# Routed experts in pair and single units of 128-row chunks, in place of units of 256 rows

## The chip, the cores and the metric

The kernel runs on one core of a Trainium2 chip. The metric is device microseconds (us) of one execution. TensorE (PE) multiplies and transposes, VectorE (DVE) and ScalarE (ACT) work on rows and on TensorE's results, GpSimd (POOL) here does small arithmetic and issues the indirect DMAs, SyncE (SP) issues plain DMAs. The kernel before took 1461.92 us as the median of three runs (1458.82 to 1463.59).

## The reference

One decoder layer over x of shape (8, 256, 512), float32: x plus a retention block with its own feed-forward, plus a WKV block over a context, plus a mixture of experts. Only the last part changes:

```
logits = x @ gate_w.T;  scores = sigmoid(logits)              # 2048 tokens, 16 experts
_, topk_idx = top_k(scores + expert_bias, 4)
topk_w = scores[topk_idx] / sum(...)
routed = sum over experts e of combine[:, e] * ((silu(x @ wg[e].T) * (x @ wu[e].T)) @ wd[e].T)
out = x + routed + shared(x)                                   # H = 512, I = 256
```

So 2048 x 4 = 8192 token rows go to 16 experts, each row through 512 -> 2 x 256 -> 512. For the inputs of the reference the experts receive 1132, 991, 408, 186, 717, 412, 475, 153, 550, 59, 145, 916, 201, 244, 787 and 816 rows.

## The kernel before, in words

Attention (`attention_phase`) and then feed-forward, WKV and the shared expert (`ffn_wkv_phase`) come first. The shared expert's last groups of tokens are still being worked on while VectorE sorts the routed rows; `moe_phase` then runs the routed experts.

**Units.** A unit is 256 rows (UT) of one expert, in two halves of 128 (UR = 2). An expert with n rows takes ceil(n / 256) units. There are always RU = 47 units, which is enough for any split of the 8192 rows; those that no expert needs are worked through too, with rows that go to spare rows behind the output. A float32 product is made of three passes of split halves (PASSES), so a unit is on TensorE:

- `turn` (L2203): 8 transposes of 128x128, the gathered token rows into columns;
- `first_layer` (L2217): 48 matmuls with 256 columns, gate and up side;
- `down` (L2230): 12 matmuls with 512 columns, 6 for each half.

**Order.** Each engine has its own hand-written program, and semaphores join them. All of them run `slot(g)` for g = 0 to 46. On TensorE slot(g) is turn(g+2), first_layer(g+1), down(g). ScalarE's slot is `w2_first(g+1)`, `x_first(g+2)`, `w1_first(g+2)`, `gated(g+1)`, `hidden_first(g+1)`, `results(g)`; VectorE's is `w2_rest(g+1)`, `set_y_at(g)`, `x_rest(g+2)`, `set_x_at(g+4)`, `w1_rest(g+2)`, `set_w_at(g+4)`, `hidden(g+1)`, `hidden_rest(g+1)`. `slots` writes slots 0 and 1 out, puts 2 to 41 in a loop of four (RING) and writes the last five (TAIL) out.

**DMAs.** GpSimd's slot(g) issues two gathers of token rows for unit g+4 (L1873, 256 KB each), one gather of weights for unit g+4 (L1883) into one of four buffers, and then, when the stores of unit g-1 have landed and the results of unit g are made, two stores that add into the output (L1900, 256 KB each). The unit numbers are dealt so that unit n and unit n+4, which share a weight buffer, are neighbours of one expert as often as possible. Where they are of the same expert only 16 of the 128 weight rows (KEPT) are fetched, 192 KB; otherwise all of them, 1536 KB. VectorE's set_y_at(g) waits until the stores of unit g-2 have landed.

**Lists.** VectorE's `places()` works out, in small steps that each wait for the one before, how many units each expert has, the place of every row, and the expert of every unit. Between them it does the shared expert's steps (L839, L843, L849). `hots` then makes eight groups of one-hot tiles (L2050 to L2059), from which TensorE (L2246) makes the list of tokens and weights by place, 94 x 2 columns wide (LR = 94 halves). `lists()` turns it into integers, and the first gathers follow.

## Time and profile before

| what | value |
|---|---|
| median of three runs | 1461.92 us (1458.82 to 1463.59) |
| profiled execution | 1466.89 us |
| its span on the core | 1465.1 us |
| mean granted TensorE clock | 0.954 |
| PE, DVE, ACT, POOL busy | 91%, 65%, 44%, 46% |
| routed experts (first gather to the end) | about 998 to 1465 us |

The span is what the hardware profiler sees from the first to the last instruction; the time of that execution is 1.8 us longer. A line of the timeline has start, duration, engine, source line, operation, what it writes and reads, how often it stands there in a row, and in brackets how long the engine stood idle before it and what it waited for. "PE" lines are matmuls, "PEld" lines are weight loads that run beside them. TensorE's busy time adds up nearly gaplessly between 1006 and 1447 us.

### The profile page before, as it was taken

Reading aid. Unit: us, or ns where it says so; the run is one execution under the profiler, and the core shown is the slowest. Engines: PE = TensorE matmul, PEld = TensorE weight load, DVE = VectorE, ACT = ScalarE, POOL = GpSimd, SP = SyncE. Lnnn points to the kernel's source line nnn. Section 1 sums busy time; section 2 is a strip of 40 time slices with the busy share of each in tenths; the row PEclk is TensorE's granted clock in tenths of the full one; section 3 lists DMA queues with packets and bytes.
Section 4 is the critical chain, followed back from the end, with each engine's and each line's share of the span. In section 5 each row is a group of like instructions: output and inputs, shape, how many; then the busy total and the mean of one; then the engine's idle time right before and its main releaser. Section 6 shows DMA issues by size and latency. Waiting matters only on the chain.

```text
span 1465.1 us, 22616 instructions
## 1 busy us (share of the span) xinstructions
PE 1339.7 (91%) x8176; PEld 1165.7 (80%) x8176; DVE 948.1 (65%) x1402; ACT 645.0 (44%) x994; POOL 670.8 (46%) x483
## 2 busy tenths in 40 slices
PE   6999999998559999999999977977999999999994
PEld 5888888887447877877778866866999999999994
DVE  6445444453244748889889999885666666666662
ACT  4222221222054535645554532113666666666662
POOL 2323342233243534444434411014888877777873
PEclk9999999999677999999999978898999999999997
DMA  6000000000032323333232300243677687877784
GB/s 233 16 15 14 14 0 14 14 0 0 0 105 76 126 101 109 107 110 121 86 130 101 101 29 28 88 158 117 153 139 170 135 242 174 200 170 171 146 229 67
DMA packets 50250, 146.97 MB, mean 100 GB/s; under 512 B 10034, under 2 KB 10290, under 8 KB 46900
## 3 DMA queue, kind: packets, MB, share of 16 engines
q0 software_dynamic: 27824, 81.95, 24.1%
q1 hardware_dynamic: 22372, 64.30, 12.7%
q8 instruction: 34, 0.56, 0.2%
q14 instruction: 20, 0.16, 0.0%
HBM read 154.46 MB, written 33.03 MB: 128 GB/s over the span
## 4 chain that ended last, share of the span: by engine, by line
PE 46%; DVE 16%; issue 4%; DMA 3%; POOL 2%; ACT 1%; POOLq 0%; DVEq 0%; ACTq 0%
PE m_g_ps L2217 15%; PE k_g_ps L1534 9%; PE k_d_ps L1546 8%; PE m_d_ps L2230 7%; DVE k_bb_sb L1226 3%; PE turns_ps L2203 2%; DMA out<-m_y_rows_sb,m_y_at_sb 2%; PE turns_ps L1556 1%; PE k_d_ps L1629 1%; POOL m_x_rows_sb L1873 1%; DVE k_ek_sb L1256 1%; DVE k_aa_sb L1234 1%; ACT k_ek_sb L1073 1%; DVE k_ev_sb L1356 1%; DVE k_hidden_halves_sb L1372 1%
## 5 line engine op out<-in xcount | busy, mean ns | idle before, releaser
L2217 PE MATMUL m_g_ps<-m_xT_halves_sb,m_w_halves_sb 128*128 128x256 f32 x2256 | 283.0, 285 | 0.0
L2217 PEld LDWEIGHTS m_g_ps<-m_xT_halves_sb,m_w_halves_sb 128*128 128x128 f32 x2256 | 274.5, 192 | 0.2 <-issue 0.2
L1900 POOL DMA_INDIRECT out<-m_y_rows_sb,m_y_at_sb x94 | 181.0, 1926 | 65.2 <-issue 35.1
L1534 PE MATMUL k_g_ps<-k_cols_halves_sb,k_w_halves_sb 128*128 128x512 f32 x768 | 190.1, 405 | 6.9 <-DVE k_hidden_halves_sb L1372 5.5
L1546 PE MATMUL k_d_ps<-k_w_halves_sb,k_hidden_halves_sb 128*128 128x512 f32 x768 | 189.1, 400 | 0.0
L1534 PEld LDWEIGHTS k_g_ps<-k_cols_halves_sb,k_w_halves_sb 128*128 128x128 f32 x768 | 149.3, 196 | 40.9 <-issue 7.5
L1546 PEld LDWEIGHTS k_d_ps<-k_w_halves_sb,k_hidden_halves_sb 128*128 128x128 f32 x768 | 144.8, 192 | 32.6 <-issue 3.5
L531 PE MATMUL proj_ps<-attn_w_halves_sb,hT_halves_sb 128*128 128x512 f32 x576 | 142.8, 402 | 2.7 <-DVE hT_halves_sb L372 2.5
L966 POOL TENSOR_TENSOR k_w_halves_sb<-k_w_raw_sb,k_w_halves_sb 128x1024 fp32r<-128x1024 f32 x34 | 82.2, 2417 | 136.5 <-ACT k_w_halves_sb L1027 136.5
L2230 PE MATMUL m_d_ps<-m_w_halves_sb,m_hidden_halves_sb 128*128 128x512 f32 x564 | 136.8, 392 | 0.0
L1873 POOL DMA_INDIRECT m_x_rows_sb<-xn_rows,m_x_at_sb x94 | 102.7, 1092 | 72.8 <-DVE m_x_at_sb L2027 42.7
L531 PEld LDWEIGHTS proj_ps<-attn_w_halves_sb,hT_halves_sb 128*128 128x128 f32 x576 | 107.6, 190 | 29.3 <-DVE attn_w_halves_sb L473 2.9
L2230 PEld LDWEIGHTS m_d_ps<-m_w_halves_sb,m_hidden_halves_sb 128*128 128x128 f32 x564 | 103.0, 188 | 19.5
L220 POOL TENSOR_TENSOR qk_rows_sb<-rot_cos_sb,rot_sin_sb 128x512 f32<-128x512 f32 x32 | 40.9, 1278 | 161.8 <-DVE rot_sin_sb L386 161.8
L1986 DVE TENSOR_TENSOR m_w_halves_sb<-m_w_raw_sb,m_w_halves_sb 128x2048 fp32r<-128x2048 f32 x47 | 107.6, 2289 | 2.6 <-ACT m_w_halves_sb L1923 2.3
L1991 DVE TENSOR_TENSOR m_w_halves_sb<-m_w_raw_sb,m_w_halves_sb 128x1024 fp32r<-128x1024 f32 x47 | 57.6, 1225 | 79.4 <-ACT m_w_halves_sb L1929 79.4
L971 POOL TENSOR_TENSOR k_w_halves_sb<-k_w_raw_sb,k_w_halves_sb 128x1024 fp32r<-128x1024 f32 x33 | 84.5, 2560 | 32.1 <-ACT k_w_halves_sb L1033 32.1
L1923 ACT ACTIVATE m_w_halves_sb<-m_w_raw_sb 128x2048 fp32r<-128x2048 f32 x47 | 90.4, 1923 | 11.3 <-DMA m_w_raw_sb<-moe_w,m_w_at_sb 11.3
L1883 POOL DMA_INDIRECT m_w_raw_sb<-moe_w,m_w_at_sb x47 | 65.9, 1402 | 59.2 <-issue 58.9
L1949 ACT ACTIVATE m_hidden_halves_sb<-m_hidden_sb 128x512 fp32r<-128x512 f32 x47 | 29.7, 632 | 141.1 <-DVE m_hidden_sb L2007 141.1
L225 POOL TENSOR_TENSOR norm_small_sb<-norm_small_sb,minus_half_sb 128x32 f32<-128x32 f32 x8 | 43.5, 5440 | 87.0 <-DVE norm_small_sb L419 87.0
L1039 ACT ACTIVATE k_g_ps<-k_g_ps,k_fc_b_sb 128x512 f32<-128x512 f32 x64 | 42.3, 661 | 63.7 <-PE k_g_ps L1534 63.2
(264 smaller groups left out, 2382.3 us busy)
## 6 DMA issues: line engine op xcount, KB each, us to landing
k_w_raw_sb<-ffn_w SPq DMA_DIRECT2D x64, 512.0 KB, 3.6
xin_sb<-x SPq DMA_DIRECT2D x8, 512.0 KB, 3.5
k_x_sb<-x SPq DMA_DIRECT2D x8, 512.0 KB, 4.2
...
```

The lines of the kernel that those rows point to most:

```text
L531: last = pe.matmul(bank, hT[:, i, st, k, :], whl[:, j, w, k, :], start=(n == 0 and k == 0), stop=(n == 2 and k == KC - 1))
L966: pool.tensor_tensor(w1h[:, par, 1, :], raw1[:, :], w1h[:, par, 0, :].bitcast(F32), ALU.subtract).then_inc(w1_lo, 1)
L971: pool.tensor_tensor(w2h[:, par, 1, :], raw2[:, :], w2h[:, par, 0, :].bitcast(F32), ALU.subtract).then_inc(w2_lo, 1)
L1534: last = pe.matmul(gps[:, c, :], w1(par, x, k, c), cols[:, y, k, bass.ds(j * TB, TB)], start=(m == 0 and k == 0), stop=(m == 2 and k == KC ...
L1546: last = pe.matmul(dps[:, t, :], hh[:, par, x, c, t * P:(t + 1) * P], w2(par, y, c), start=(e == 0 and m == 0 and c == 0), stop=(e == FS - ...
L1873: pool.indirect_dma_start(xr[:, g.par, h, :], None, xn, bass.IndirectOffsetOnAxis(x_at[:, g.par, h:h + 1], 0))\
L1883: pool.indirect_dma_start(raw[g.ring][:, :], None, w_rows_of, bass.IndirectOffsetOnAxis(w_at[:, g.ring, :], 0), bounds_check=(NE + 1) * P ...
L1900: pool.indirect_dma_start(out, bass.IndirectOffsetOnAxis(y_at[:, g.par, h:h + 1], 0), y[:, g.par, h, :], None, compute_op=ALU.add)\
L1923: act.activation(w1h[:, g.par, 0, :], raw[g.ring][:, 0:W1], ACT.Copy).then_inc(w1_hi, 1)
L1986: dve.tensor_tensor(w1h[:, g.par, 1, :], raw[g.ring][:, 0:W1], w1h[:, g.par, 0, :].bitcast(F32), ALU.subtract).then_inc(w1_lo, 1)
L2217: last = pe.matmul(gps[:, g.par, part, c, :], w1h[:, g.par, i, w:w + P], xh[:, g.par, j, k, :], start=(m == 0 and k == 0), stop=(m == 2 an ...
L2230: last = pe.matmul(dps[:, h, :], hh[:, g.par, i, c, h * P:(h + 1) * P], w2h[:, g.par, j, c * D:(c + 1) * D], start=(m == 0 and c == 0), st ...
```

## The change

A unit may now be a pair of chunks (256 rows) or a single chunk (128 rows). An expert with c = ceil(n / 128) chunks gets floor(c / 2) pair units and, if c is odd, one single unit. There are 32 pair units (numbers 0 to 31) and 15 single units (32 to 46), 47 units as before, and 79 halves in place of 94. Pairs that find no room among the 32 spill into two single units. In a single unit there is one gather, 4 transposes, one split of the token columns, 6 down matmuls, one result and one store; hidden rows are worked on 128 wide. The first layer stays at 48 matmuls with 256 columns (the second half of them holds what an earlier unit left). The deal of unit numbers runs over the pairs alone; single units follow in falling order of expert. Weights are gathered by the same rule. With TAIL = 19 the loop covers slots 2 to 25, and slots 26 to 46 are written out.

The core of the diff:

```diff
-RU = (B * S * TOPK + NE * (UT - 1)) // UT
-LR = RU * UR
+LR = (B * S * TOPK + NE * (P - 1)) // P
+SINGLES = NE - 1
+PAIRS = (LR - SINGLES) // UR
+RU = PAIRS + SINGLES
...
+                self.tokens = slice(0, P if self.known and self.n >= PAIRS else UT)
+                self.rows = 1 if self.known and self.n >= PAIRS else UR
...
-        HEAD, TAIL = 2, 5
+        HEAD, TAIL = 2, SINGLES + RING
...
-                for h in range(UR):
-                    pool.wait_ge(y_made, UR * g.n + (h + 1)).then_inc(pool_passed, 1)
+                for h in range(g.rows):
+                    pool.wait_ge(y_made, g.rows_ahead() + (h + 1)).then_inc(pool_passed, 1)
...
-                act.activation(hh[:, g.par, 0, :, :], hid[:, :, :], ACT.Copy).then_inc(hid_hi, 1)
+                act.activation(hh[:, g.par, 0, :, g.tokens], hid[:, :, g.tokens], ACT.Copy).then_inc(hid_hi, 1)
...
             def turn(g):
-                for h in range(UR):
+                for h in range(g.rows):
...
             def down(g):
-                for h in range(UR):
+                for h in range(g.rows):
...
-    order = np.arange(RU) // RING + np.arange(RU) % RING * ((RU + RING - 1) // RING)
+    order = pair // RING + pair % RING * (PAIRS // RING)
```

Three places in the engines' programs follow. The first is VectorE in `places()`, where the units of each expert are counted; `m_units_over_sb` and `m_chunks_over_sb` say which units or chunks an expert reaches, `m_units_sb` counts them. Before:

```order
L2103 TENSOR_TENSOR m_units_over_sb<-m_counts_incl_sb,k_routing_consts_sb 128x128
L2106 TENSOR_REDUCE m_units_sb<-m_units_over_sb 128x16
L2107 SCALAR_TENSOR_TENSOR m_unit_ends_sb<-k_routing_ones_sb,m_units_sb 128x16
L2109 TENSOR_TENSOR m_first_place_sb<-m_unit_ends_sb,m_units_sb 128x16
L2110 TENSOR_SCALAR m_first_place_sb<-m_first_place_sb 128x16
L2111 TENSOR_TENSOR m_rank_sb<-m_rank_sb,m_first_place_sb 128x256
```

The same place now:

```order
L2124 TENSOR_TENSOR m_chunks_over_sb<-m_counts_incl_sb,k_routing_consts_sb 128x256
L2128 TENSOR_REDUCE m_units_sb<-m_chunks_over_sb 128x16
L2129 TENSOR_REDUCE m_odd_chunks_sb<-m_chunks_over_sb 128x16
...
L2134 SCALAR_TENSOR_TENSOR m_odd_ends_sb<-k_routing_ones_sb,m_odd_chunks_sb 128x16
L2136 TENSOR_TENSOR m_odd_chunks_sb<-m_odd_ends_sb,m_odd_chunks_sb 128x16
L2137 TENSOR_SCALAR m_odd_move_sb<-m_odd_chunks_sb 128x16
...
L2142 TENSOR_SCALAR m_units_sb<-m_units_sb 128x16
L2143 TENSOR_TENSOR m_picked_sb<-m_rank_sb,m_units_sb 128x256
L2146 TENSOR_TENSOR m_picked_sb<-m_picked_sb,m_odd_move_sb 128x256
L2149 TENSOR_TENSOR m_rank_sb<-m_rank_sb,m_first_place_sb 128x256
L2152 TENSOR_TENSOR m_rank_sb<-m_rank_sb,m_picked_sb 128x256
```

Six steps have become sixteen: seven new ones of 16 or fewer columns (one of them a reduction over 128) and three of 256, and the comparison is twice as wide.

The second is also VectorE, further on, where each unit's expert is found. Before:

```order
L2140 TENSOR_TENSOR m_experts_past_sb<-k_routing_consts_sb,m_unit_ends_sb 128x705
L2145 TENSOR_REDUCE m_unit_expert_sb<-m_experts_past_sb 128x47
L2146 TENSOR_SCALAR m_weight_rows_sb<-m_unit_expert_sb,k_routing_consts_sb 128x47
L2148 TENSOR_TENSOR m_weights_kept_sb<-m_unit_expert_sb 128x43
L2149 SCALAR_TENSOR_TENSOR m_weight_rows_sb<-m_weights_kept_sb,k_routing_consts_sb,m_weight_rows_sb 128x43
```

And now:

```order
L2179 TENSOR_TENSOR m_experts_past_sb<-k_routing_consts_sb,m_unit_ends_sb 128x752
L2183 TENSOR_REDUCE m_unit_expert_sb<-m_experts_past_sb 128x47
L2179 TENSOR_TENSOR m_odd_experts_past_sb<-k_routing_consts_sb,m_odd_ends_sb 128x240
L2183 TENSOR_REDUCE m_odd_expert_sb<-m_odd_experts_past_sb 128x15
L2185 SCALAR_TENSOR_TENSOR m_odd_expert_sb<-m_unit_expert_sb,m_odd_expert_sb 128x15
L2187 SCALAR_TENSOR_TENSOR m_unit_expert_sb<-m_unit_expert_sb 128x15
L2189 TENSOR_TENSOR m_unit_expert_sb<-m_unit_expert_sb,m_odd_expert_sb 128x15
L2190 TENSOR_SCALAR m_unit_expert_sb<-m_unit_expert_sb 128x47
L2191 TENSOR_SCALAR m_weight_rows_sb<-m_unit_expert_sb,k_routing_consts_sb 128x47
L2193 TENSOR_TENSOR m_weights_kept_sb<-m_unit_expert_sb 128x43
L2194 SCALAR_TENSOR_TENSOR m_weight_rows_sb<-m_weights_kept_sb,k_routing_consts_sb,m_weight_rows_sb 128x43
```

Six steps more stand there. In both places the shared expert's `k_hidden_halves_sb` step (L843 before, L846 now) follows behind them on VectorE.

The third is TensorE at the end of the program. Before, the last slots are:

```order
L2203 MATMUL turns_ps<-identity,m_x_rows_sb 128x128 x8
L2217 MATMUL m_g_ps<-m_xT_halves_sb,m_w_halves_sb 128x256 x48
L2230 MATMUL m_d_ps<-m_w_halves_sb,m_hidden_halves_sb 128x512 x12
L2217 MATMUL m_g_ps<-m_xT_halves_sb,m_w_halves_sb 128x256 x48
L2230 MATMUL m_d_ps<-m_w_halves_sb,m_hidden_halves_sb 128x512 x24
```

And now, where the first three rows are a slot that repeats:

```order
L2248 MATMUL turns_ps<-identity,m_x_rows_sb 128x128 x4
L2262 MATMUL m_g_ps<-m_xT_halves_sb,m_w_halves_sb 128x256 x48
L2275 MATMUL m_d_ps<-m_w_halves_sb,m_hidden_halves_sb 128x512 x6
L2262 MATMUL m_g_ps<-m_xT_halves_sb,m_w_halves_sb 128x256 x48
L2275 MATMUL m_d_ps<-m_w_halves_sb,m_hidden_halves_sb 128x512 x12
```

The first layer is as it was; the transposes and the down matmuls of a single unit are half as many.

## Rows read from the trace of the kernel before

**Rows 1.** Chain of work that ended last: start, us, engine, tile, line, count.

```profile
1013.35 0.87 PE turns_ps L2203 x8
...
1032.98 5.75 PE m_g_ps L2217 x48
1038.74 2.76 PE m_d_ps L2230 x12
```

**Rows 2.** Timeline, one slot and the next: start, us, engine, line.

```profile
1398.66 1.05 ACT L1929 ACTIVATE m_w_halves_sb<-m_w_raw_sb 128x1024 fp32r<-128x1024 f32 x1
...
1402.52 2.29 DVE L1986 TENSOR_TENSOR m_w_halves_sb<-m_w_raw_sb,m_w_halves_sb 128x2048 fp32r<-128x2048 f32 x1 [0.16 <-ACT m_w_halves_sb L1923]
...
1407.94 6.00 PE L2217 MATMUL m_g_ps<-m_xT_halves_sb,m_w_halves_sb 128*128 128x256 f32 x48
...
1417.32 6.00 PE L2217 MATMUL m_g_ps<-m_xT_halves_sb,m_w_halves_sb 128*128 128x256 f32 x48
```

**Rows 3.** Timeline of GpSimd, a slot that fetches all weight rows.

```profile
1399.94 1.91 POOL L1883 DMA_INDIRECT m_w_raw_sb<-moe_w,m_w_at_sb  x1 [0.30 <-issue]
...
1402.16 1.62 POOL L1900 DMA_INDIRECT out<-m_y_rows_sb,m_y_at_sb  x1 [0.31 <-issue]
...
1413.10 1.62 POOL L1900 DMA_INDIRECT out<-m_y_rows_sb,m_y_at_sb  x1 [1.87 <-DMA out<-m_y_rows_sb,m_y_at_sb]
```

**Rows 4.** The same, first stores of two slots with kept weights.

```profile
1365.39 1.62 POOL L1900 DMA_INDIRECT out<-m_y_rows_sb,m_y_at_sb  x1 [0.31 <-issue]
...
1374.05 1.62 POOL L1900 DMA_INDIRECT out<-m_y_rows_sb,m_y_at_sb  x1 [0.34 <-issue]
```

**Rows 5.** Timeline, VectorE's latest wait for a store, TensorE's next turn.

```profile
1272.79 0.17 DVE L2034 TENSOR_SCALAR m_y_at_sb<-m_list_sb 128x2 int32 x1 [3.05 <-DMA out<-m_y_rows_sb,m_y_at_sb]
...
1275.83 1.03 PE L2203 MATMUL turns_ps<-identity,m_x_rows_sb 128*128 128x128 f32 x8
```

**Rows 6.** Timeline, the first weight loads, three issued in a row.

```profile
957.67 1.93 POOL L1883 DMA_INDIRECT m_w_raw_sb<-moe_w,m_w_at_sb  x1 [45.19 <-issue]
...
965.90 1.91 ACT L1923 ACTIVATE m_w_halves_sb<-m_w_raw_sb 128x2048 fp32r<-128x2048 f32 x1 [8.78 <-DMA m_w_raw_sb<-moe_w,m_w_at_sb]
...
969.57 1.91 ACT L1923 ACTIVATE m_w_halves_sb<-m_w_raw_sb 128x2048 fp32r<-128x2048 f32 x1 [0.81 <-DMA m_w_raw_sb<-moe_w,m_w_at_sb]
```

**Rows 7.** DMA queues of the page: packets, MB, share of 16 engines.

```profile
q0 software_dynamic: 27824, 81.95, 24.1%
```

**Rows 8.** The end: TensorE's last work, a store's landing, the last store.

```profile
1441.10 5.63 PE L2230 MATMUL m_d_ps<-m_w_halves_sb,m_hidden_halves_sb 128*128 128x512 f32 x24
...
1450.19 4.83 DMA out<-m_y_rows_sb,m_y_at_sb
...
1457.77 1.56 POOL L1900 DMA_INDIRECT out<-m_y_rows_sb,m_y_at_sb  x1 [0.30 <-issue]
```

**Rows 9.** Chain of work, steps of places() on VectorE.

```profile
930.90 0.30 DVE m_units_sb L2106
931.22 0.20 DVE m_unit_ends_sb L2107
931.87 0.44 DVE m_rank_sb L2111
```

**Rows 10.** Timeline of VectorE, two of the four one-hot steps.

```profile
983.65 0.94 DVE L2050 TENSOR_TENSOR m_row_hot_sb<-m_place_row_starts_sb,k_routing_consts_sb 128x752 f32<-128x752 f32 x1
984.50 1.22 DVE L2052 TENSOR_TENSOR m_place_hot_sb<-m_place_columns_sb,k_routing_consts_sb 128x1024 f32<-128x1024 f32 x1
```

**Rows 11.** Chain of work, the list matmuls of one group.

```profile
991.42 2.83 PE turns_ps L2246 x16
```

**Rows 12.** Timeline of TensorE, two shared-expert down groups.

```profile
939.91 3.01 PE L1629 MATMUL k_d_ps<-k_w_halves_sb,k_hidden_halves_sb 128*128 128x512 f32 x12 [0.66 <-DVE k_hidden_halves_sb L843]
...
959.13 5.46 PE L1629 MATMUL k_d_ps<-k_w_halves_sb,k_hidden_halves_sb 128*128 128x512 f32 x12 [3.44 <-DVE k_hidden_halves_sb L843]
```

**Rows 13.** Windows: stretch, length, busy us (count) of PE, PEld, DVE, ACT, POOL, granted clock, DMA share, GB/s.

```profile
958.00:960.00 2.00, 0.87 (x2) 0.78 (x3) 1.97 (x4) 0.00 (x0) 1.69 (x2) 0.50 0.01 4
```

More of the change, by code:

```diff
@@ L1760, in moe_phase @@
         edges = np.cumsum([0] + ROUTING)
-        before, same, starts, unit_no, expert_row, columns, row_starts, unused, token_no, beyond = (
+        before, same, starts, unit_no, single_no, expert_row, columns, row_starts, unused, token_no, beyond = (
             done.consts[:, edges[n]:edges[n + 1]] for n in range(len(ROUTING)))
@@ L1779, in moe_phase @@
         wk = sb("place_weights", [P, TOPK, NT])
[L1780 removed]
+        past = sb("experts_past", [P, RU, NE])
+        odd_past = sb("odd_experts_past", [P, SINGLES, NE])
         unit_e = sb("unit_expert", [P, RU])
@@ L1839, in first, with stored @@
                 return self.known and self.c < n
-        HEAD, TAIL = 2, 5
+        HEAD, TAIL = 2, SINGLES + RING
+        def stored(turns):
+            return turns * UR if not isinstance(turns, int) else turns + min(turns, PAIRS // 2)
         def slots(eng, slot, start=0, end=UN - TAIL):
@@ L1994, in x_rest @@
             def x_rest(g):
-                for h in range(UR):
+                for h in range(g.rows):
                     part = slice(h * P, (h + 1) * P)
-                    dve.wait_ge(x_hi, UR * g.n + (h + 1))
+                    dve.wait_ge(x_hi, g.rows_ahead() + (h + 1))
                     dve.tensor_tensor(xh[:, g.par, 1, :, part],
@@ L2301, in routing_constants @@
     token = 1 + column + P * np.arange(NT, dtype=np.float32)[None, :]
-    order = np.arange(RU) // RING + np.arange(RU) % RING * ((RU + RING - 1) // RING)
-    assert sorted(order) == list(range(RU))
-    starts = (UT * order[:, None] + P * np.arange(UR)[None, :]).reshape(-1)
+    pair, single = np.arange(PAIRS), np.arange(SINGLES)
+    order = pair // RING + pair % RING * (PAIRS // RING)
+    assert sorted(order) == list(pair)
+    row_no = np.concatenate([(UR * order[:, None] + np.arange(UR)[None, :]).reshape(-1), UR * PAIRS + single])
+    unit_no = np.concatenate([order, PAIRS + single // UR])
     beyond = np.where(column < KEPT, 0, (NE + 1) * P).astype(np.float32)
-    return {"routing": np.concatenate([before, rows(same), rows(UT * np.arange(B)), rows(order), row,
-                                       rows(np.arange(P)), rows(starts), unused, token, beyond], 1)}
+    return {"routing": np.concatenate([before, rows(same), rows(P * np.arange(CH)), rows(unit_no),
+                                       rows(SINGLES - 1 - single), row,
+                                       rows(np.arange(P)), rows(P * row_no), unused, token, beyond], 1)}
 def kernel(**inputs):
```

101 lines of the change are left out of this document (67 added, 34 removed).

## The prediction

> **What bounds the kernel now.** I read the chain of waits first, then the timeline of one slot, then GpSimd's timeline with the DMA queues, and last the stretch ahead of the first unit.
>
> From 1006 to 1447 us the chain is TensorE alone: turn 0.87 us, first layer 5.75, down 2.76, in all 9.38 us a slot [rows 1]. The timeline agrees: first layers start at 1407.94 and 1417.32, 9.38 apart, and no row of TensorE has idle time before it [rows 2]. So what leaves TensorE leaves the time, as long as nothing else comes up to it. Behind TensorE stands GpSimd with the stores. In slots that fetch all weight rows the first stores are 10.94 us apart, 1402.16 to 1413.10, the second of them after a wait for the landing [rows 3]; with kept weights the next comes 8.66 us later [rows 4]. The store chain thus falls behind with every full load and recovers with every kept one.
>
> Two stretches are not TensorE's. Between 928 and 994 us VectorE makes the lists, in a chain that it shares with the last groups of the shared expert. Behind TensorE's last matmul (1441.10 + 5.63 = 1446.7) the stores of the last units still go out one unit after the other, until the span ends at 1465.1, 18.4 us later [rows 8].
>
> **1. Half the downs and turns.** Fifteen single units each drop 6 of 12 down matmuls, 2.76 / 2 = 1.38 us, and 4 of 8 transposes, 0.87 / 2 = 0.43 us [rows 1]. That is 15 x 1.81 = 27.2 us, and a single slot is 7.57 us. The first layer's 5.75 us stay, since it stays 256 wide. ScalarE, VectorE and GpSimd lose work too, and it all lies beside TensorE: I count it at nothing. Does it still lie beside? In a slot the weights' split begins on ScalarE when the last result is copied (1398.66), VectorE ends the first-layer weights at 1402.52 + 2.29 = 1404.8, and TensorE wants them at 1407.94: 3.1 us to spare [rows 2]. A single slot gives TensorE 1.8 us less, so about 1.3 us are left, a little more by the shorter token split. TensorE stays the bound there. Cost: nothing; if that cover were gone, each 0.1 us a slot is 1.5 us.
>
> **2. Loads of weights.** From the rows per expert (in the reference section) I worked out which units need a full load. Before: 17 of 47. The bytes check it: 188 transfers of 0.262 MB, 30 loads of 0.197 and 17 of 1.573 make 81.9 MB, and the queue moved 81.95 [rows 7]. Now there are 23, though the single units are nearly all empty or kept: units 0 to 3, 9 to 11, 13 to 16, 19, 22, 25, 26, 31 to 34, 43 to 46. A load is issued four slots ahead, so 15 fall in pair slots (seven of the eight slots 5 to 12), and 4 in single slots.
>
> In single slots there is room: two of the first loads begin to be used 965.90 and 969.57, so a full load takes the engines 3.67 us once they stream [rows 6]; one store and one gather fewer than in a pair slot lie beside it. In pair slots a run of full loads pushes the stores back. Three at the end of the program kept the stores about 10.1 us apart on average (10.94 the longest, [rows 3]), so each costs some 0.7 us of slack, and a kept slot gives 0.7 back (9.38 - 8.66, [rows 4]). How much slack there is shows at VectorE's latest wait: set_y_at ran at 1272.79, behind it come 3.6 us of splits, ending 1276.4, and TensorE wanted them after its turn, 1275.83 + 0.87 = 1276.7 [rows 1, 5]. Some 0.3 us were left there. Slots 5 to 7 bring the stores to that point, slot 8 gives 0.7 back, and slots 9 to 12 take 2.8. So TensorE is kept waiting about 1.5 to 2 us; the four of slots 27 to 30 start rested and just fit. Bounds: 0, as in the trace of before, and 15 x 0.7 = 10.5 if nothing is given back. I take +1.5, near the lower, since recovery is in the rows.
>
> On this a rule of the Trainium skill speaks against the change: DMA: Bandwidth & Descriptors, section on the anatomy of one DMA, puts a transfer issued by GpSimd at about 2.0 us fixed plus its bytes at 436 GB/s. Its rate is what the trace has (1.573 MB in 3.67 us are 429 GB/s [rows 6]). Were the fixed part paid one after the other, a single slot with a full load (three transfers, 2.1 MB) would by an estimate from that page take 10.8 us; but by the same sum a pair slot with five would take 16 us, and 10.94 is what was measured, so fixed parts overlap.
>
> **3. The end.** Let TensorE end at E. The last unit but one has its result 1.38 us before, its single store starts at about E - 0.4, lands 4.8 us later and lets the last store start 0.9 us after that, at E + 5.4: before, a store issued at 1450.19 landed at 1455.0 and the next unit's followed at 1455.9. From the last store's start to the end of the span it was 1465.1 - 1457.77 = 7.3 us [rows 8]. So the end is E + 12.7 in place of E + 18.4: -5.7 us. Store chain and TensorE are level by then, since a store and its landing (5.7 us) are shorter than a single slot. If the full loads of units 43 to 46 still hold the chain back, up to 3 us of this are lost.
>
> **4. VectorE's longer lists.** The first place adds a reduction (0.30 + 0.02 us to the next step), six steps of 16 columns (0.20 + 0.02 each), three of 256 (0.44 + 0.02), and the comparison widens by 128 (0.13): 3.1 us [rows 9]. The second adds two steps of 240 columns (0.44 each), four short ones (0.22) and 0.1 by width: 1.9 us. Both stand ahead of a k_hidden_halves step that TensorE waits for, and so on the path: +5.0. Against it the one-hot steps shrink from 752 to 632 columns. Between 752 (0.94) and 1024 (1.22) a column costs 1.03 ns, so a step saves 0.12 us [rows 10]. The first group's saving is lost, because VectorE waits for TensorE behind it; one step of the second and three in each of the last six groups count: 19 x 0.12 = 2.3. The list matmuls are 158 wide in place of 188: 2.83 x 30 / 188 = 0.45 us, twice on the path [rows 11]: 0.9. With 0.1 for the list steps: 5.0 - 3.3 = +1.7 us.
>
> **5. The granted clock.** TensorE's down group of 12 matmuls took 3.01 us after 0.66 us of waiting, and 5.46 us after 3.44, when the granted clock was 0.50, its 1.2 GHz level [rows 12, 13]. The 3.1 us of the first place come on top of that 0.66 us gap: 3.8 us. So I expect one more such group at the lower level, +2.45 us. Bounds: 0 if the clock holds, 4.9 if a second gap, widened by 1.9 us, also brings it down. The Trainium skill (TensorE: Matmul & The Clock Gate, Part 1) calls the throttled state the default, which activity releases; read strictly, for both gaps, it would give the 4.9.
>
> **Sum.** 1465.1 - 27.2 - 5.7 + 1.7 + 2.45 + 1.5 = 1437.85, that is -27.25. The profiled execution took 1466.89, 5.0 above the median of the runs shown; on that median it is 1461.92 - 27.25 = 1434.7 us.
>
> **The rivals.**
> - *Nothing is lost on the way* (clock holds, stores never reach TensorE): 1434.7 - 2.45 - 1.5 = 1430.7 us. For it: TensorE waited for nothing in before's routed part; against it: the run of seven full loads in eight slots, and a gap longer than the 3.44.
> - *Full loads in pair slots keep TensorE waiting each time*, 15 x 0.7 = 10.5 in place of 1.5: 1443.7 us. For it: only 0.3 us of slack at the worst point [rows 5]. Against: 8.66 us in kept slots [rows 4].
> - *Single slots are held by the stores' latency*, at the 8.66 us of rows 4 in place of 7.57: 15 x 1.09 = 16.4, 1451 us. Against: 1.9 us of that interval are the second store's issue.
> - *The added code gives the gain back*: 16 more slots are written out, and if each cost 1.7 us for fetching instructions, time is unchanged, about 1462 us. Against: slots 42 to 46 were written out before, and 1407.94 to 1417.32 is such a slot at 9.38 us [rows 2].
> - *Slower: the DMA engines set the pace at every full load.* The place is GpSimd's wait for the last store, ahead of which a full load is queued; the price is 10.94 us a slot [rows 3] and no recovery: 15 x 1.56 + 4 x 3.37 = 36.9 in place of 1.5, 1434.7 + 35.4 = 1470 us. It decides from 28.8 / 19 = 1.5 us a load. For it: three loads in a row did give such intervals. Against: TensorE did not stop for them.
>
> **Chances.** Forecast 0.64 (1432 to 1439), nothing lost 0.12, waits in pair slots 0.11, latency in single slots 0.06, code 0.03, slower 0.04. Range 1427 to 1446: it takes in the first three, the runs' own spread of 2 to 3 us, and leaves the rest out. About 0.3%, 4.4 us, is what a measurement can tell from no change. Faster 0.93, same 0.03, slower 0.04.
>
> **What would show it.** The interval of first layers: 9.38 us in pair slots, 7.57 in single ones, with idle time of TensorE only around slots 10 to 13. From the last matmul to the end about 12.7 us. The first layer of unit 0 about 4 us later than 1006. TensorE's down group near 943 us at clock 0.50. Queue bytes: 158 x 0.262 + 23 x 1.573 + 24 x 0.197 = 82.3 MB. It is wrong if single slots are longer than 8 us, if TensorE waits more than 5 us for weights or stores, or if the first unit starts more than 8 us later.

## The result, and the profile after

The changed kernel takes 1456.51 us (median of 16 runs, 1450.80 to 1461.48), the kernel before in the same job 1463.49 (16 runs, 1458.55 to 1470.86). The ratio is 0.9947, 95% interval 0.9928 to 0.9965: faster by 7.8 us, where 27.25 were forecast. When both were run again (e10 below) it was 0.9932, 0.9909 to 0.9955, or 10 us. The direction was right and the size wrong by nearly 20 us; the time lies outside the range.

One caution for reading the profiles. The unchanged work ahead of the expert lists ends anywhere between 918 and 934 us in the profiled executions. So I compare them from the first step of the lists, 928.02 us before and 929.44 after: from there to the end it is 537.1 us before and 523.4 after, 13.7 less. By the timings the gain is 8 to 10 us. Every kernel below stands 2 to 9 us better against before in its profile than in its timing, so some of this probably belongs to the one profiled execution of before. One to two us of it are found under point 4 below; the rest is argued, not shown.

The page after: the span; GpSimd's store group before and after (count, busy us, mean ns, idle); the queue.

```profile
span 1452.8 us, 21828 instructions
...
L1920 POOL DMA_INDIRECT out<-m_y_rows_sb,m_y_at_sb x79 | 177.7, 2249 | 75.7 <-issue 32.4
```

```profile
L1900 POOL DMA_INDIRECT out<-m_y_rows_sb,m_y_at_sb x94 | 181.0, 1926 | 65.2 <-issue 35.1
```

```profile
q0 software_dynamic: 24464, 82.34, 23.0%
```

The bytes are as forecast (82.3 MB; before, [rows 7]). The surprise stands in the store line: 15 stores fewer, and yet GpSimd spends almost the same time on them, because one costs 2249 ns instead of 1926.

TensorE in the changed kernel: the step from pair units to single ones, then single slots, and last two late ones.

```profile
1309.88 5.99 PE L2262 MATMUL m_g_ps<-m_xT_halves_sb,m_w_halves_sb 128*128 128x256 f32 x48
...
1318.87 5.99 PE L2262 MATMUL m_g_ps<-m_xT_halves_sb,m_w_halves_sb 128*128 128x256 f32 x48
...
1327.15 0.66 PE L2248 MATMUL turns_ps<-identity,m_x_rows_sb 128*128 128x128 f32 x4 [0.90 <-DMA m_x_rows_sb<-xn_rows,m_x_at_sb]
1329.35 5.98 PE L2262 MATMUL m_g_ps<-m_xT_halves_sb,m_w_halves_sb 128*128 128x256 f32 x48 [1.54 <-issue]
...
1347.55 5.98 PE L2262 MATMUL m_g_ps<-m_xT_halves_sb,m_w_halves_sb 128*128 128x256 f32 x48
1355.12 5.99 PE L2262 MATMUL m_g_ps<-m_xT_halves_sb,m_w_halves_sb 128*128 128x256 f32 x48
...
1402.23 5.99 PE L2262 MATMUL m_g_ps<-m_xT_halves_sb,m_w_halves_sb 128*128 128x256 f32 x48 [0.56 <-issue]
1410.54 5.99 PE L2262 MATMUL m_g_ps<-m_xT_halves_sb,m_w_halves_sb 128*128 128x256 f32 x48 [0.50 <-issue]
```

A single slot is 7.57 us where nothing is in the way (1347.55 to 1355.12), as worked out. (At the step there are slots of about 8.95 us, a pair's downs with the turn of a single unit; 1309.88 to 1318.87 is such a one.) But one interval is 10.48 us (1318.87 to 1329.35), the next 10.63, and late ones are about 8.3. In [rows 2] no first layer had idle time in front; here some have it, in brackets. From unit 31's first layer to unit 46's it is 125.9 us; the kernels below in which nothing is held need 116.0. So some 10 us are lost in the single slots.

**Where they go.** GpSimd and VectorE in two single slots of the changed kernel:

```profile
1376.14 3.60 POOL L1920 DMA_INDIRECT out<-m_y_rows_sb,m_y_at_sb  x1 [1.18 <-DVE m_x_at_sb L2048]
1380.04 0.99 POOL L1893 DMA_INDIRECT m_x_rows_sb<-xn_rows,m_x_at_sb  x1 [0.30 <-issue]
1381.33 1.42 POOL L1903 DMA_INDIRECT m_w_raw_sb<-moe_w,m_w_at_sb  x1 [0.30 <-issue]
1383.75 3.59 POOL L1920 DMA_INDIRECT out<-m_y_rows_sb,m_y_at_sb  x1 [1.00 <-DVE m_x_at_sb L2048]
```

```profile
1382.85 0.15 DVE L2055 TENSOR_SCALAR m_y_at_sb<-m_list_sb 128x1 int32<-128x1 f32 x1 [0.98 <-DMA out<-m_y_rows_sb,m_y_at_sb]
1382.92 0.68 DVE L2018 TENSOR_TENSOR m_xT_halves_sb<-turns_ps,m_xT_halves_sb 128x512 fp32r<-128x512 f32 x1
...
1383.58 2.28 DVE L2006 TENSOR_TENSOR m_w_halves_sb<-m_w_raw_sb,m_w_halves_sb 128x2048 fp32r<-128x2048 f32 x1
...
1390.74 0.15 DVE L2055 TENSOR_SCALAR m_y_at_sb<-m_list_sb 128x1 int32<-128x1 f32 x1 [1.26 <-DMA out<-m_y_rows_sb,m_y_at_sb]
```

A store takes 3.6 us, not the 1.62 of [rows 3, 4]. It starts at 1383.75, w1_rest (line 2006, 2048 columns, both inputs in SBUF) at 1383.58, 0.17 us ahead. w1_rest ends at 1385.86 and the store at 1387.34, 1.48 later: it does its own 1.5 us of work only once VectorE's instruction is over. Both were released by the same event, the landing of the store before: the bracket at 1382.85 shows VectorE waiting for it, and GpSimd issues 0.9 us behind it. (The bracket of GpSimd's row names VectorE's step L2048. In the kernel GpSimd waits at this place for the row numbers, the landing and the result, and not for L2048; the profile names only what came last before the start. In [rows 8] too a store follows the landing by 0.9 us.) In a pair slot VectorE has both halves of x_rest (1.29 us) in between, so the store gets in first. Two rows of before that show it:

```profile
1355.95 1.29 DVE L1998 TENSOR_TENSOR m_xT_halves_sb<-turns_ps,m_xT_halves_sb 128x512 fp32r<-128x512 f32 x2
```

```profile
1356.69 1.62 POOL L1900 DMA_INDIRECT out<-m_y_rows_sb,m_y_at_sb  x1 [0.60 <-issue]
```

(They show too that x_rest, which reads PSUM, does not hold a store: this one began while it ran and took 1.62 us.) The kernel before had the sign in its trace, in the second store of a pair, which began while w1_rest ran (its row is in [rows 2], 1402.52 to 1404.81) and ended 1.44 us behind it:

```profile
1404.08 2.17 POOL L1900 DMA_INDIRECT out<-m_y_rows_sb,m_y_at_sb  x1 [0.30 <-issue]
```

The first store of that pair (1402.16, [rows 3]) had begun 0.36 us ahead of w1_rest and was not held: who begins first decides. The change halves x_rest to 0.68 us, and w1_rest moves ahead of the store. The later store lands later, which releases VectorE later, and the order repeats: a loop of landing, w1_rest, store, landing, of 7.5 to 7.9 us (1382.85 to 1390.74 is 7.89), and of 8.1 to 8.4 while the full loads of units 43 to 46 are under way; TensorE's slot is 7.57. All twelve stores of single units that meet a w1_rest took 3.5 to 3.6 us, and so did the first stores of the last three pairs, beside which VectorE already splits the x of single units. The two slots of 10.48 and 10.63 us lie there: they cost 6 of the 10 us. VectorE stands in front of TensorE in it, since w1_rest comes behind set_y_at. VectorE's waits for landings, 1010 to 1440 us, first before, then after (total, times, longest us):

```profile
DVE m_y_at_sb L2034 <- DMA out<-m_y_rows_sb,m_y_at_sb: 27.2, 21, 3.0
```

```profile
DVE m_y_at_sb L2055 <- DMA out<-m_y_rows_sb,m_y_at_sb: 50.8, 33, 4.0
```

The Trainium skill (SBUF — State Buffer, section "SBUF: two separate sides") states the rule behind this: VectorE and GpSimd share a port pair that is locked for a whole instruction by the one that starts first, and "the other fully blocks"; for a VectorE instruction with two inputs in SBUF it says this only against a GpSimd operation that reads SBUF. The rows agree for a store that starts second: 3.6 us for 1.6. They differ the other way round, and the measurement decides: w1_rest at 1402.52 began 0.36 us into a store and took its usual 2.29 us [rows 2, 3].

### The profile page after: what moved, and what is told of

It is laid out like the page before. It is cut to its first block, busy times and chain, and to the rows that moved or that the text cites. A ratio compares the mean times of both kernels' runs of the same rounds, so it can differ in the third digit from the quotient of the medians.

```text
span 1452.8 us, 21828 instructions
## 1 busy us (share of the span) xinstructions
PE 1317.7 (91%) x8026; PEld 1143.2 (79%) x8026; DVE 930.7 (64%) x1403; ACT 620.5 (43%) x964; POOL 646.1 (44%) x453
## 4 chain that ended last, share of the span: by engine, by line
PE 49%; DVE 16%; issue 2%; DMA 2%; ACT 1%; POOL 1%; POOLq 0%; DVEq 0%; ACTq 0%
PE m_g_ps L2262 18%; PE k_g_ps L1537 9%; PE k_d_ps L1549 8%; PE m_d_ps L2275 7%; DVE k_bb_sb L1229 3%; PE turns_ps L2248 2%; PE k_d_ps L1632 1%; PE turns_ps L1559 1%; DMA out<-m_y_rows_sb,m_y_at_sb 1%; DVE k_ek_sb L1259 1%; DVE k_aa_sb L1237 1%; ACT k_ek_sb L1076 1%; DVE k_ev_sb L1359 1%; DVE k_hidden_halves_sb L1375 1%; DVE k_ev_sb L1227 1%
## 5 line engine op out<-in xcount | busy, mean ns | idle before, releaser
L1920 POOL DMA_INDIRECT out<-m_y_rows_sb,m_y_at_sb x79 | 177.7, 2249 | 75.7 <-issue 32.4
L2275 PE MATMUL m_d_ps<-m_w_halves_sb,m_hidden_halves_sb 128*128 128x512 f32 x474 | 116.6, 392 | 0.9 <-ACT m_y_rows_sb L1977 0.9
L1893 POOL DMA_INDIRECT m_x_rows_sb<-xn_rows,m_x_at_sb x79 | 86.7, 1097 | 63.4 <-DVE m_x_at_sb L2048 37.9
L2275 PEld LDWEIGHTS m_d_ps<-m_w_halves_sb,m_hidden_halves_sb 128*128 128x128 f32 x474 | 86.0, 189 | 17.2 <-DVE m_hidden_halves_sb L2032 1.3
L1969 ACT ACTIVATE m_hidden_halves_sb<-m_hidden_sb 128x512 fp32r<-128x512 f32 (+1 forms) x47 | 26.5, 564 | 151.4 <-DVE m_hidden_sb L2027 151.4
L1903 POOL DMA_INDIRECT m_w_raw_sb<-moe_w,m_w_at_sb x47 | 60.3, 1283 | 67.3 <-issue 67.3
```

The costliest lines, as they stand in the source:

```text
L1893: pool.indirect_dma_start(xr[:, g.par, h, :], None, xn, bass.IndirectOffsetOnAxis(x_at[:, g.par, h:h + 1], 0))\
L1903: pool.indirect_dma_start(raw[g.ring][:, :], None, w_rows_of, bass.IndirectOffsetOnAxis(w_at[:, g.ring, :], 0), bounds_check=(NE + 1) * P ...
L1920: pool.indirect_dma_start(out, bass.IndirectOffsetOnAxis(y_at[:, g.par, h:h + 1], 0), y[:, g.par, h, :], None, compute_op=ALU.add)\
L2275: last = pe.matmul(dps[:, h, :], hh[:, g.par, i, c, h * P:(h + 1) * P], w2h[:, g.par, j, c * D:(c + 1) * D], start=(m == 0 and c == 0), st ...
```

## The experiments

The theory: the hold just read, which the expectations call the phase theory or the block theory. Rivals: the full weight loads set the pace; VectorE has too much work for a shorter slot; the added code. "List to end" is the profiled execution from the first list step to the end of the span; "slots" the interval of first layers in most single slots.

| kernel | ratio to before (95%) | list to end, us | slots, us | stores in single slots, us |
|---|---|---|---|---|
| before | 1 | 537.1 | 9.38 | 1.6, 2.2 |
| changed | 0.9947 (0.9928 to 0.9965) | 523.4 | 7.57 to 10.6 | 3.6 |
| changed again (e10) | 0.9932 (0.9909 to 0.9955) | 524.3 | 7.57 to 10.9 | 3.6 |
| e1 ring of four | 0.9964 (0.9942 to 0.9987) | 527.2 | 7.57 | 1.6 to 3.65 |
| e2 w1_rest in 4 | 0.9883 (0.9842 to 0.9924) | 514.5 | 7.57 | 1.6 to 2.6 |
| e2b x_rest twice | 0.9871 (0.9832 to 0.9911) | 515.9 | 7.57 | 1.6 to 2.6 |
| e3 all kept | 0.9895 (0.9854 to 0.9936) | 513.9 | 7.57 | 3.6 |
| e4 ring, all split | 0.9848 (0.9804 to 0.9892) | 509.7 | 7.57 | 1.6 to 1.9 |
| e5 all split | 0.9877 (0.9829 to 0.9925) | 509.7 | 7.57 | 1.6 to 2.0 |
| e6 before, all split | 0.9985 (0.9953 to 1.0016) | 532.7 | 9.38 | (pairs) 1.6 to 2.1 |
| e7 128 wide | one run, 1455.3 us | 524.0 | 7.2 to 11.9 | 3.6 |
| e8 e4 and 128 wide | 0.9817 (0.9780 to 0.9853) | 505.8 | 7.19 | 1.6 to 2.1 |
| e9 w1_rest in 2 | one run, 1449.8 us | 516.9 | 7.57 | 1.6 to 2.5 |
| e11 before, y_at late | 1.0255 (1.0227 to 1.0282) | 570.2 | 9.4 to 12.3 | (pairs) 1.6 to 3.4 |

**More work, faster (e2b).**

```
                     dve.wait_ge(x_hi, g.rows_ahead() + (h + 1))
+                    if g.rows == 1:
+                        dve.tensor_tensor(xh[:, g.par, 1, :, P:2 * P], xps..., xh[:, g.par, 0, :, 0:P]..., ALU.subtract)
```

> In the single units VectorE makes the lower half of x twice (an added instruction of about 0.65 us, its result in the unused upper half), so that w1_rest starts as late behind set_y_at as it does in a pair slot. Phase theory: the store of GpSimd then gets in ahead of w1_rest, takes about 1.6 us instead of 3.6, and the kernel becomes FASTER by 4 to 8 us (1449 to 1453) although 10 us of work were added to VectorE. Any theory in which VectorE's amount of work, the loads or the landing set the pace: the same time or slower by up to 10 us (1456 to 1466).

Measured: 0.9871, a median of 1443.8 us against the changed kernel's 1456.5: 13 us faster, by ratio 11, with 10 us of useless work on VectorE. That is more than the 4 to 8 us expected, and it excludes every theory by which VectorE's amount of work counts. Its timeline of a late single slot:

```profile
1365.07 1.61 POOL L1920 DMA_INDIRECT out<-m_y_rows_sb,m_y_at_sb  x1 [0.51 <-issue]
```

```profile
1366.35 0.15 DVE L2059 TENSOR_SCALAR m_y_at_sb<-m_list_sb 128x1 int32<-128x1 f32 x1
...
1367.67 2.28 DVE L2006 TENSOR_TENSOR m_w_halves_sb<-m_w_raw_sb,m_w_halves_sb 128x2048 fp32r<-128x2048 f32 x1
```

The store takes 1.61 us again and is over before w1_rest begins, and VectorE waits for no landing (no bracket at 1366.35): the chain has fallen so far below TensorE's pace that nobody waits for it. The hold has not gone, it falls on the next gather of token rows, which from 1345 to 1395 us takes 2.17 us in place of 1.0, and for which nobody waits there either.

**The hold made shorter (e2, e9).** w1_rest of single units as four or two instructions, the same work:

```
-                dve.tensor_tensor(w1h[:, g.par, 1, :], raw[g.ring][:, 0:W1], ...)
+                n = W1 // 4 if g.rows == 1 else W1          # e9: W1 // 2
+                for o in range(0, W1, n):
+                    last = dve.tensor_tensor(w1h[:, g.par, 1, o:o + n], raw[g.ring][:, o:o + n], ...)
```

> In the single units w1_rest (2048 columns, 2.28 us) is issued as four instructions of 512 columns, the same work plus about 0.2 us. Phase theory: GpSimd's store gets in after at most one piece, so a store in a single slot takes at most about 2.2 us instead of 3.6, the store chain falls from 7.6 to 8.3 us to under 7 us, single slots become 7.6 us, and the time falls to about 1449 (1446 to 1453); the two slots of 10.5 us, which begin with pair units, go only in part. If it is instead the landing or the loads that set the pace, the store's duration and the time stay (1456 to 1458).

> The split of w1_rest in the single units only, in two pieces of 1024 columns (1.2 us each) in place of four of 512. Block theory, by the length of one instruction: a store that meets a piece is held for up to 1.2 us and ends 1.5 us after the piece, so the longest store of the single slots is 2.5 to 2.8 us, between the 3.6 of the whole and the 1.6 to 2.0 of the quarters; the store chain then has a slot of about 6.5 us and single slots are 7.57. Rival (the number of VectorE instructions, or the delay of the following ones, is what counts): 3.6 or 1.6, not between.

Measured: e2 0.9883, 1447.1 us; e9 a single run of 1449.8. The longest store at the step from pairs to singles was 3.6 us with the whole instruction, 2.54 with halves and 2.0 with quarters. One later store in e2 took 2.62, more than the 2.2 expected. It met w2_rest (line 2014), which e2 leaves whole: it began 0.09 us behind it and ended 1.48 us after its end.

```profile
1349.91 1.23 DVE L2014 TENSOR_TENSOR m_w_halves_sb<-m_w_raw_sb,m_w_halves_sb 128x1024 fp32r<-128x1024 f32 x1 [1.10 <-ACT m_w_halves_sb L1949]
1350.00 2.62 POOL L1920 DMA_INDIRECT out<-m_y_rows_sb,m_y_at_sb  x1 [0.30 <-issue]
```

A row of e9, and the VectorE instructions under it:

```profile
1320.47 2.54 POOL L1920 DMA_INDIRECT out<-m_y_rows_sb,m_y_at_sb  x1 [4.10 <-DMA out<-m_y_rows_sb,m_y_at_sb]
```

```profile
1320.30 2.35 DVE L2008 TENSOR_TENSOR m_w_halves_sb<-m_w_raw_sb,m_w_halves_sb 128x1024 fp32r<-128x1024 f32 x2
```

The first of the two halves ends near 1321.5, the store at 1323.01, 1.5 later again. The length of one instruction is what sets the hold. In the pair slots, left alone, e2 still lost 2.8 us and e9 3.7.

**Without the full loads (e3).** Behind the first four units every unit counts as kept, so it works with other weights.

```
-                step(lambda: dve.tensor_tensor(kept[:, :], unit_e[:, RING:RU], unit_e[:, 0:RU - RING], ALU.is_equal))
+                step(lambda: dve.tensor_scalar(kept[:, :], unit_e[:, RING:RU], -1.0, None, ALU.is_gt))
```

> Behind the first four units no full weight load is made: every unit is treated as one whose weights are kept (the 19 full loads behind them go, and so a part of the computation uses other weights). Load theory: all slots fall to 9.38 and 7.57, the 10.5 us slots go, and about 10 us are won (1446). Phase theory: the store is still held by w1_rest in every single slot and the kept slots stay at 7.6 to 7.9; what goes is the 0.4 to 0.7 us more in the four last slots and the first jam at units 31 to 34, 4 to 6 us in all (1451).

Measured: 1446.9 us, 0.9895. Both theories had a part. The stores stay at 3.6 us in the single slots, as the hold says. But first layers come at 7.57 nearly to the end, and pair slots slip nowhere, as the loads say; 9.5 us from list to end is more than the 4 to 6 I gave the hold theory. So it takes both: a held store makes a loop of 7.5 to 7.9 us, which a rested chain can bear for ten slots and one behind by four full loads can't. e5 below has all its full loads and loses nothing, so the loads alone don't slow this kernel.

**VectorE untied from the landing (e1).** Four row-number buffers for two (GpSimd's store reads the same four), and in place of the landing VectorE waits only until ScalarE has copied the results of the units up to g-2.

```
-                    dve.wait_ge(y_stored[g.par], 16 * stored(g.turn))
-                dve.tensor_scalar(y_at[:, g.par, 0:g.rows], ...)
+                    dve.wait_ge(y_made, g.rows_ahead(-1))
+                dve.tensor_scalar(y_at[:, g.ring, 0:g.rows], ...)
```

> VectorE's row numbers for the stores (m_y_at_sb) get a ring of four instead of two, so VectorE waits in set_y_at for no store that is still under way; the stores still go one after the other. Phase theory (in the single slots one landing starts both GpSimd's next store and VectorE, whose w1_rest then begins just ahead of the store and holds it for 2 us): VectorE is no longer started by the landing, the two fall apart in most slots, the mean store in the single slots goes from 3.6 to about 2 us, the first layers of the single slots come at 7.6 to 7.7 us, the slots of 10.5 us near unit 31 go, and 1456.5 becomes about 1447 (1444 to 1451). Load theory (the full weight loads at units 31 to 34 and 43 to 46 set the pace): single slots stay at 7.8 to 8.3, time within 2 us of 1456.5. Code-fetch theory: no change either.

Measured: 1458.9 us, 0.9964: no faster than the changed kernel. This expectation was wrong, though not the hold: the twelve stores that meet a w1_rest came down from 3.6 us to 2.9 on average, not to 2. One of its slots:

```profile
1389.38 2.02 POOL L1903 DMA_INDIRECT m_w_raw_sb<-moe_w,m_w_at_sb  x1 [0.30 <-issue]
1391.71 3.65 POOL L1920 DMA_INDIRECT out<-m_y_rows_sb,m_y_at_sb  x1 [0.31 <-issue]
```

```profile
1389.29 1.23 DVE L2011 TENSOR_TENSOR m_w_halves_sb<-m_w_raw_sb,m_w_halves_sb 128x1024 fp32r<-128x1024 f32 x1 [1.69 <-ACT m_w_halves_sb L1949]
...
1391.58 2.29 DVE L2006 TENSOR_TENSOR m_w_halves_sb<-m_w_raw_sb,m_w_halves_sb 128x2048 fp32r<-128x2048 f32 x1 [0.35 <-ACT m_w_halves_sb L1943]
```

Untied, VectorE follows TensorE, and w1_rest meets the stores in any phase, here 0.13 us ahead of one. Now the pair slots suffer as well: 12 of them were 0.1 to 1.6 us too long, 8 us in all, where the changed kernel lost 0.9. There the hold had moved from the stores to the gather of weights: between 1130 and 1290 us a gather takes 1.92 us on average (1.10 in the changed kernel) and a store 1.70 (1.95). From unit 31 to 46 e1 won 4.0 us, 121.9 in place of 125.9: nearly all single slots are 7.57, and 5 us are still lost at the step from pairs to singles. The wait that looked like a cost had kept the pair slots in good order; that it was the longer gathers that cost them 8 us is argued, not shown.

**Everything split (e5, e4, and the control e6).** w1_rest in four and w2_rest in two pieces of 512 columns in all units; e4 with the ring too; e6 the kernel before.

> As the split of the single slots (w1_rest as four pieces of 512 columns), now in the pair slots too, and w2_rest (1024 columns) as two pieces of 512, in all units. Block theory (GpSimd's DMA instruction can't be worked out while one VectorE instruction with two inputs in SBUF runs, so the length of ONE such instruction sets the hold): in pair slots the second store (2.17 us) and the gather of weights (1.9 us) shorten too, the store chain keeps up with a run of full loads, and the pair slots lose 0 to 1.5 us in all in place of the 3.2 of the split in single slots alone: about 1445 (1442 to 1448). If the slips of the pair slots come from the loads' traffic alone: as the split in single slots, 1447, or 1 to 2 us more for the added instructions.

> The ring of four row-number buffers, which alone was no faster, with the split of all w1_rest and w2_rest. Block theory: the ring alone left VectorE free to slide its 2.28 us instructions over the stores at any phase; with pieces of 0.6 us this costs little, so VectorE waits for no landing and pair slots hold 9.38: 1442 to 1446, the fastest so far or equal to the split alone. Rival (the ring itself is slow, because VectorE then runs ahead and delays the gathers of x, whatever the length of its instructions): 1450 to 1459.

> Control: the kernel before with the same split of w1_rest and w2_rest. There TensorE never waited for a store, and only the second store of a pair was held, by 0.6 us. Block theory: no change of the time, 0.998 to 1.001 of before (at most 1.5 us faster by the end). Rival (splitting is good in itself, for instance since TensorE gets its weights sooner or VectorE's work overlaps better): 5 to 10 us faster, as in the changed kernel.

Measured: e5 1444.4 us, e4 1440.0, e6 no change (0.9985). e5 and e6 fell where the hold theory had them; e4 came out 2 us faster than its range. In e4 and e5 every slot of a pair is 9.38 us and every single slot 7.57 (8.94 for three at the step, 7.22 for the last), with no slip at all. All full loads and all written-out slots are in them, so neither the loads nor the added code slow TensorE by themselves. The ring, worthless alone, does no harm once the pieces are short; whether it adds something to the split is unclear, the intervals overlap and both need 509.7 us from list to end. e6 shows no gain from the split where no store is held long. Its interval reaches from 7 us faster to 2 slower, so a small gain isn't excluded, but none came from TensorE's pace: its slots are 9.38 us as before. Its profile is 4.4 us shorter from list to end, 2.0 of them ahead of the first unit (point 4 below).

**The fault put into the kernel before (e11).** No work is added, nothing halved.

```
-                set_y_at(g)
                 if (g + 2).exists:
                     x_rest(g + 2)
+                set_y_at(g)
+                if (g + 2).exists:
```

> The kernel before, pairs only, with VectorE's slot in another order: x_rest (1.29 us, both halves) now ahead of set_y_at instead of behind it; no work is added or taken away. Block theory: where VectorE waits for a landing in set_y_at, w1_rest now begins 0.2 us behind it, ahead of GpSimd's store (0.85 us behind the landing); that first store of a pair is held to the end of w1_rest plus 1.5 us, 3.1 us in place of 1.62, as in the changed kernel's single slots. The store chain then takes 10.1 us a kept slot, more than TensorE's 9.38, and stays locked: up to 40 x 0.7 us slower, about 1485 (1470 to 1500), although not one half down was removed. Amount-of-work theory (single slots have too little to cover something) and load theory: no hold in a kernel of pairs, 1458 to 1466, or a little faster since the halves of x are ready sooner.

Measured: 1495.8 us, 1.0255, the slowest of all, by moving one instruction of 0.17 us behind another of 1.29. It is 10 us more than expected; TensorE's waits for late gathers of x, 9.2 us in 21 turns, may be that part. GpSimd's whole slot, then VectorE beside it:

```profile
1358.75 1.75 POOL L1873 DMA_INDIRECT m_x_rows_sb<-xn_rows,m_x_at_sb  x1 [0.31 <-issue]
1360.81 0.97 POOL L1873 DMA_INDIRECT m_x_rows_sb<-xn_rows,m_x_at_sb  x1 [0.30 <-issue]
1362.08 1.01 POOL L1883 DMA_INDIRECT m_w_raw_sb<-moe_w,m_w_at_sb  x1 [0.30 <-DMA out<-m_y_rows_sb,m_y_at_sb]
1363.40 2.69 POOL L1900 DMA_INDIRECT out<-m_y_rows_sb,m_y_at_sb  x1 [0.31 <-issue]
1366.40 1.70 POOL L1900 DMA_INDIRECT out<-m_y_rows_sb,m_y_at_sb  x1 [0.30 <-issue]
```

```profile
1361.99 0.17 DVE L2034 TENSOR_SCALAR m_y_at_sb<-m_list_sb 128x2 int32 x1 [1.17 <-DMA out<-m_y_rows_sb,m_y_at_sb]
...
1362.30 2.29 DVE L1986 TENSOR_TENSOR m_w_halves_sb<-m_w_raw_sb,m_w_halves_sb 128x2048 fp32r<-128x2048 f32 x1
```

w1_rest ends at 1364.59, the store at 1366.09: the same 1.50 us. So a kernel of pairs alone has the hold as well, as soon as the landing lets w1_rest in ahead. The rest of the loop is another, though: in this slot the store came behind GpSimd's own gathers and not behind the landing. GpSimd stands idle only 0.3 us ahead of each of its five instructions, and they take 9.65 us (1358.75 to 1368.40), more than TensorE's 9.38.

**The first layer 128 wide (e7, e8).** `xh[..., g.tokens]` and `gps[..., g.tokens]` in the matmul; e8 is e4 with it.

> The single units' first layer made 128 wide in place of 256 (same results). If a matmul's time goes by its columns, it falls from 5.75 to about 2.9 us, and the single slots become those of ScalarE, VectorE or the store chain, whose store is held by w1_rest as now: 7.6 to 8.3 us, no gain (1456). If the type costs more per column below 256 columns, it stays at 5.75 or grows up to 11.5 us: 1456 to 1545.

> The ring of four row-number buffers with the split of w1_rest and w2_rest, and the single units' first layer 128 columns wide. With the store held by w1_rest the 128-wide layer gave single slots of 7.17 us at best but 7.6 to 8.6 in most, and no gain. Block theory: with the hold gone TensorE sets the pace, single slots come at 7.15 to 7.25 us in place of 7.57, 15 x 0.4 = 6 us less: 1434 (1431 to 1438), if ScalarE's 5.0 us a slot and the store chain (0.9 + 1.6 + 3.0 = 5.5 us) stay below it. Rival (the single slots are bound by something other than TensorE and the store, which 7.57 only hides): no change against the 256-wide one, 1440.

Measured: e7 1455.3 us, e8 1438.4 (just above its range) with a ratio of 0.9817. A first layer of 48 matmuls takes 5.56 us in place of 5.99 as the timeline shows it:

```profile
1360.50 5.56 PE L2268 MATMUL m_g_ps<-m_xT_halves_sb,m_w_halves_sb 128*128 128x128 f32 x48
...
1367.70 5.56 PE L2268 MATMUL m_g_ps<-m_xT_halves_sb,m_w_halves_sb 128*128 128x128 f32 x48
```

Half the columns save 7%, not half. With the store held no gain is seen, in one run; without, slots are 7.19 us. One slot of 8.06 came near the end. e8 is the lowest ratio measured, faster than before by 27 us (22 to 32); from e4 its interval can't be told apart.

**The changed kernel once more (e10).**

> The changed kernel unaltered, once more with a profile and five rounds beside the others. Block theory: the single slots repeat (stores 3.5 to 3.6 us, first layers 7.57 to 8.4 apart, since one landing starts both engines each time), while the pair slots, in which full loads and holds meet by chance, differ from run to run: 1 us of slips in the first profile, here anything from 1 to 8; ratio to before 0.993 to 0.997. Rival (all of it is fixed by the program): the slips of the pair slots are the same 0.9 us at the same units.

Measured: as expected, stores of 3.6 us in each single slot again; the pair slots slipped at units 13 and 15 by 2.5 us (0.9 the first time), and the first single slots took 8.58, 10.91 and 9.06 us.

## Why the prediction was wrong

1. **Half the downs and turns: the step that failed.** The TensorE part was sized well. In e5, where no store is held for more than 0.4 us, the stretch from unit 30's first layer to the last matmul is 134.75 us, before it was 160.72: 26.0 of the 27.2 us forecast; the last slot saved 1.6 us and not 2.76, as TensorE waits there for the last results. What failed is the sentence that the work of ScalarE, VectorE and GpSimd lies beside TensorE, "Cost: nothing". I looked only at whether the weights' split comes in time for TensorE (1.3 us left), and took the store's 1.62 us of [rows 3, 4] as its price in any order. Making x_rest shorter moved w1_rest ahead of the store and made it 3.6 us. Cost: 9.9 us in the single slots (125.9 for 116.0). The same kind of row stood before me: [rows 3] has a gather of 1.91 us where others take 1.0, and I didn't ask why. The second failed sentence is in the loads: "in single slots there is room". It was there for the bytes; for a chain that had to make up for units 31 to 34 with 3.6 us stores it was not.
2. **Loads in pair slots: +1.5 forecast, +0.9 and +2.5 seen** in two profiles of the changed kernel, at units 16, 19 and 25 in the first, and 13 and 15 in the second. Waits were forecast at slots 10 to 13 only; these are near it in the second alone. The size was about right, but it isn't traffic alone: it is 0.0 with the full loads and all splits (e5, e4), and 0.0 with the hold and no full loads (e3).
3. **The end: mis-sized.** Forecast 12.7 us behind the last matmul, measured 16.0 (1436.76 to 1452.8), so 3.3 of the 5.7 us were not won. About 1.2 of it is the late store chain: the last store but one starts 0.85 us after the last matmul and not 0.4 before it. About 2.2 is my 7.3 us from the last store to the end [rows 8]. That store rode 1.87 us behind its pair's first. A lone last store takes 9.5 us (1443.31 to 1452.8), in all the kernels with single units 9.3 to 9.8. What the 9.5 consist of beyond a landing of 4.8 stays open.
4. **Longer lists and 5. the clock: the sum close to this one profile, the clock's part not.** The first step on the finished lists came at 999.73 us, before at 994.27: 4.0 us later once the 1.4 us by which the lists began later are taken off. The terms forecast add up to 4.15. I gave one group 2.45 us more; two groups lost some, and the one of 5.46 us in [rows 12] got cheaper:

```profile
944.39 4.61 PE L1632 MATMUL k_d_ps<-k_w_halves_sb,k_hidden_halves_sb 128*128 128x512 f32 x12 [3.72 <-DVE k_hidden_halves_sb L846]
957.69 4.33 PE L1632 MATMUL k_d_ps<-k_w_halves_sb,k_hidden_halves_sb 128*128 128x512 f32 x12 [2.94 <-DVE k_hidden_halves_sb L846]
968.48 4.61 PE L1632 MATMUL k_d_ps<-k_w_halves_sb,k_hidden_halves_sb 128*128 128x512 f32 x12 [3.31 <-DVE k_hidden_halves_sb L846]
```

```profile
946.00:948.00 2.00, 2.00 (x7) 1.52 (x6) 1.90 (x4) 0.00 (x0) 0.00 (x0) 0.50 0.00 0
...
958.00:960.00 2.00, 2.00 (x8) 1.60 (x7) 2.00 (x3) 0.00 (x0) 0.00 (x0) 0.77 0.00 0
960.00:962.00 2.00, 2.00 (x6) 1.54 (x6) 1.88 (x3) 0.00 (x0) 0.00 (x0) 0.50 0.00 0
```

Against 3.01, 3.02 and 5.46 us before that is 1.6 + 1.3 - 0.85 = 2.05. So both widened gaps were followed by the 1.2 GHz level (0.50), but each for only a part of its group. What the same gap costs also differs from one execution to the next. e6 and e11 have the lists of the kernel before, and the same 3.44 us ahead of the third group; first e6, then e11, each with a stretch inside the group:

```profile
953.91 3.02 PE L1629 MATMUL k_d_ps<-k_w_halves_sb,k_hidden_halves_sb 128*128 128x512 f32 x12 [3.44 <-DVE k_hidden_halves_sb L843]
```

```profile
954.00:956.00 2.00, 2.00 (x9) 1.67 (x10) 1.65 (x2) 0.00 (x0) 1.39 (x3) 1.00 0.57 111
```

```profile
949.16 4.49 PE L1629 MATMUL k_d_ps<-k_w_halves_sb,k_hidden_halves_sb 128*128 128x512 f32 x12 [3.44 <-DVE k_hidden_halves_sb L843]
```

```profile
951.00:953.00 2.00, 2.00 (x6) 1.56 (x5) 0.00 (x0) 0.00 (x0) 1.00 (x1) 0.50 0.96 362
```

That is 3.02, 4.49 and 5.46 us for the same 12 matmuls behind the same gap. From the first list step to unit 0's first layer it is 76.2, 77.2 and 78.2 us in e6, e11 and before, and 82.1 in the changed kernel. Against these three the lists cost 3.9 to 5.9 us, so the agreement with 4.15 is partly the luck of the profile of before. The Trainium skill (TensorE: Matmul & The Clock Gate, Part 1) calls the throttled state the default, which activity releases. The trace agrees that the lower level follows gaps; the strict reading, 4.9 us for two gaps, did not come out, it was 2.05, and in e6 the clock stayed at 1.00 behind a gap of 3.44.

The rival nearest to the result was "single slots are held by the stores' latency". I gave it 6%, because the second store's issue is gone. That was true, and 2.0 us of hold took its place.

The parts of the changed kernel's profile add up: +3.9 us up to the first unit, +0.6 from there to unit 30, -16.0 from unit 30 to TensorE's last matmul, -2.3 behind it, in all -13.7 (the parts are rounded). So of the nearly 20 us that were missing, 13.5 are in these steps, and the 4 to 6 us between this profile and the timings stay open.

With the hold removed (e4, e5) the profile is 27.4 us shorter from the lists on. That this equals the forecast's 27.25 is partly luck: in e5 the four parts are +3.6, -0.5, -26.0 and -4.5, where +4.15, +1.5, -27.2 and -5.7 were forecast. The timings give 18 us for e5 (11 to 25) and 22 for e4 (16 to 29), so of those 27 some 5 to 9 are not in the timings.
